# A transformer block of windowed attention and a gated feed-forward part: one gate weight split a unit sooner, the first norm done in halves by two engines, low-rank products with the high part first

## The diff under test

One more weight chunk, `("pair", 1)`, is split in the last unit of the attention, behind that unit's exponentials (ACT) and its probabilities (DVE), instead of after the attention. Of the first block's rows ACT now normalises columns 0 to 255 and DVE columns 256 to 511 in a new function `norm_right`; TensorE waits for both before it turns them. `low_rank` issues three products of y's high part before it waits for the low part, and has the same number of matmuls as before. In the first steps of the feed-forward part the turn and the split of the first gate come ahead of the turn and the split of block 1's y.

```diff
--- before.py
+++ after.py
@@ -127,7 +127,7 @@
 
 
 FIRST_CHUNKS = {-1: LEAD + 3}
-SPLIT_LIMITS = {-1: 6, 0: 2, 1: 2, 2: 2, 7: 2, UNITS - 1: 1}
+SPLIT_LIMITS = {-1: 6, 0: 2, 1: 2, 2: 2, 7: 2, UNITS - 1: 2}
 AFTER_FILL = [0, 1, 0, 1, 1, 0, 0]
 WHOLE_FILL = ("q", LEAD)
 
@@ -309,7 +309,7 @@
 
         rows_added, stats_done, moments_done, var_done, pow_done = (
             sem("rows_added"), sem("stats_done"), sem("moments_done"), sem("var_done"), sem("pow_done"))
-        centred, half_scaled = sem("centred"), sem("half_scaled")
+        centred, half_scaled, right_normed = sem("centred"), sem("half_scaled"), sem("right_normed")
         newton_done, rstd_done, factors_done, normed, last_normed = (
             sem("newton_done"), sem("rstd_done"), sem("factors_done"), sem("normed"), sem("last_normed"))
         y_turned, y_hi_done, y_split = sem("y_turned"), sem("y_hi_done"), sem("y_split")
@@ -595,6 +595,7 @@
 
                 pe.wait_ge(normed, b + 1)
                 if b == 0:
+                    pe.wait_ge(right_normed, 1)
                     pe.wait_ge(o_split, UNITS)
                 else:
                     pe.wait_ge(y_split, b)
@@ -616,16 +617,20 @@
             def low_rank(b):
 
                 chunk, cols = ("lora_a", 0), slice(b * P, (b + 1) * P)
-                pe.wait_ge(y_split, b + 1)
+                pe.wait_ge(y_hi_done, b + 1)
                 pe.wait_ge(w_split, plain_no(chunk) + 1)
                 if b == 0:
                     pe.wait_ge(pt_split, UNITS)
                 else:
 
                     pe.wait_ge(g_split, 1)
+                to, factors = ps_low[:, cols], [w(chunk, slice(k * P, (k + 1) * P))[0] for k in range(KD)]
+                for k in range(KD - 1):
+                    pe.matmul(to, factors[k], y(k, cols)[0], start=k == 0, stop=False)
+                pe.wait_ge(y_split, b + 1)
                 for k in range(KD):
-                    mm = stacked_sums(ps_low[:, cols], w(chunk, slice(k * P, (k + 1) * P))[0], y(k, cols), k == 0, k == KD - 1)
-                mm.then_inc(low_done, 1)
+                    pe.matmul(to[0:WHOLE, :], factors[k][:, 0:WHOLE], y(k, cols)[1], start=False, stop=False)
+                pe.matmul(to, factors[KD - 1], y(KD - 1, cols)[0], start=False, stop=True).then_inc(low_done, 1)
 
             def b_cols(t, p, tiles=1):
 
@@ -661,10 +666,10 @@
                             at = (p * KD + k) * P
                             three(to, w(chunk, slice(at, at + P)), y(k, slice(0, OWN)), k == 0, False)
                         mm = pe.matmul(to, b_cols(i, p), low_stack[:, :], start=False, stop=True)
+                    if p == 0 and 0 < i < PAIRED:
+                        turn_g(i - 1)
                     if p == 0 and i == 1:
                         turn_y(1)
-                    if p == 0 and 0 < i < PAIRED:
-                        turn_g(i - 1)
                 mm.then_inc(up_done, 1)
 
             def turn_g(i):
@@ -835,8 +840,8 @@
 
             def norm_rows(call):
                 act.wait_ge(factors_done, call + 1)
-                b = call % BLOCKS
-                act.activation(rows[:, b, :], rows[:, b, :], ACT.Identity, bias=neg_mean[:, call:call + 1],
+                b, cols = call % BLOCKS, slice(0, DIM if call else HALF)
+                act.activation(rows[:, b, cols], rows[:, b, cols], ACT.Identity, bias=neg_mean[:, call:call + 1],
                                scale=rstd[:, call:call + 1]).then_inc(normed, 1)
 
             def split_y(b):
@@ -903,18 +908,17 @@
             act.wait_ge(const_set, 1)
             act.activation(warm[:, :], minus_half[:, :], ACT.Silu)
 
-            for chunk in STEP_SPLITS[0][:2]:
-                split_w(chunk)
+            split_w(STEP_SPLITS[0][0])
             split_o(UNITS - 1)
             norm_rows(0)
             split_y(0)
             low_hi(0)
-            for chunk in STEP_SPLITS[0][2:]:
+            for chunk in STEP_SPLITS[0][1:]:
                 split_w(chunk)
             norm_rows(1)
             gate_curve(0)
+            gate_hi(0)
             split_y(1)
-            gate_hi(0)
             gate_curve(1)
             low_hi(1)
             for i in range(1, HT):
@@ -1141,6 +1145,11 @@
                 dve.wait_ge(rstd_done, call + 1)
                 dve.scalar_tensor_tensor(out=neg_mean[:, col], in0=moments[:, call, 0:1], scalar=-1.0, in1=rstd[:, col],
                                          op0=ALU.mult, op1=ALU.mult).then_inc(factors_done, 1)
+
+            def norm_right():
+
+                dve.tensor_scalar(rows[:, 0, HALF:DIM], rows[:, 0, HALF:DIM], moments[:, 0, 0:1], rstd[:, 0:1], ALU.subtract, ALU.mult)\
+                    .then_inc(right_normed, 1)
 
             def add_part():
 
@@ -1238,24 +1247,24 @@
                     split_w(chunk)
             split_o(UNITS - 2)
             split_pt(UNITS - 1)
-            split_w(STEP_SPLITS[0][0])
             add_rows(0)
             row_stats(0)
             variance(0)
             split_o(UNITS - 1)
             factors(0)
-            split_w(STEP_SPLITS[0][1])
+            norm_right()
+            split_w(STEP_SPLITS[0][0])
             split_y(0)
             add_rows(1)
             row_stats(1)
             low_lo(0)
             variance(1)
             factors(1)
-            for chunk in STEP_SPLITS[0][2:]:
+            for chunk in STEP_SPLITS[0][1:]:
                 split_w(chunk)
             make_gate(0)
+            split_g(0)
             split_y(1)
-            split_g(0)
             make_gate(1)
             low_lo(1)
             for i in range(1, HT):
```

## The computation

```
x = layernorm(x + attn(x) @ wo)      # 32 query heads, 8 key heads, window of 128, rope, softmax
h1 = x @ w1.T + 2 * (x @ A1.T) @ B1.T
h3 = x @ w3.T + 2 * (x @ A3.T) @ B3.T
g = silu(h1) * h3
x = layernorm(x + g @ w2.T + 2 * (g @ A2.T) @ B2.T)   # float32; x: 2 x 1024 x 512, hidden 1376, rank 16
```

## Where the time went without the edit

| what | value |
|---|---|
| time, median of 3 runs | 242.63 us (242.62 to 243.02) |
| profiled execution: its own time | 242.78 us |
| profiled execution: span of the slowest core | 241.1 us (cores 239.6 to 241.1) |
| granted TensorE clock, mean by core | 0.993 to 0.999 |
| PE busy | 232.0 us (96%) |
| DVE busy | 184.1 us (76%) |
| ACT busy | 151.9 us (63%) |
| POOL busy | 123.4 us (51%) |
| chain that ended last | PE 90%, ACT 2%, DVE 2%, issue 2%, DMA 2%, POOL 1% |
| PE's waits of over 0.1 us, all | 1.5 us for `ones`, 1.0 for ACT `rows` L839, 0.7 for ACT `x_hi`, 0.2 for DVE `w_lo` |

### Its profile

The page is one execution under the profiler, slowest core; times in us unless marked ns, Lnnn a source line. Parts: engine busy times, 40 slices in busy tenths (PEclk is TensorE's granted clock), DMA queues, the critical chain, the costliest instruction groups (busy, mean ns, idle before and its releaser), DMA issues.

```text
span 241.1 us, 4284 instructions; the slowest of 8 cores (239.6 to 241.1 us)
## 1 busy us (share of the span) xinstructions
PE 232.0 (96%) x1529; PEld 210.9 (87%) x1529; DVE 184.1 (76%) x281; ACT 151.9 (63%) x328; POOL 123.4 (51%) x126
## 2 busy tenths in 40 slices
PE   6999999999999999999999999999989999999990
PEld 2899999998998998998989999988869989999980
DVE  1568698889899989888988977877576468588664
ACT  3466877786777697596677676556724346666442
POOL 0037988899799579775985948523300000000003
PEclk9999999999999999999999999999999999999998
DMA  7998377153544534344536400499941147970002
GB/s 142 298 279 268 99 191 205 44 178 113 147 149 161 174 114 140 141 154 154 165 99 190 160 0 4 126 251 292 273 158 31 58 144 223 227 215 5 1 0 87
DMA packets 12117, 35.30 MB, mean 146 GB/s; under 512 B 1472, under 2 KB 1856, under 8 KB 12096
## 3 DMA queue, kind: packets, MB, share of 16 engines
q1 hardware_dynamic: 11952, 34.90, 48.9%
q10 hardware_dynamic: 144, 0.13, 0.2%
HBM read 34.50 MB, written 0.52 MB: 145 GB/s over the span
## 4 chain that ended last, share of the span: by engine, by line
PE 90%; ACT 2%; DVE 2%; issue 2%; DMA 2%; POOL 1%; ACTq 0%; POOLq 0%
PE ps_proj L433 11%; PE ps_proj L435 11%; PE ps_proj L434 11%; PE ps_scores L543 7%; PE ps_outs L434 7%; PE ps_outs L435 7%; PE ps_outs L433 7%; PE ps_pt L553 3%; PE ps_proj L519 3%; PE ps_o L433 3%; PE ps_o L435 3%; PE ps_o L434 3%; PE ps_scores L433 2%; PE ps_scores L434 2%; PE ps_scores L435 2%
## 5 line engine op out<-in xcount | busy, mean ns | idle before, releaser
L1023 DVE TENSOR_TENSOR w_lo<-w_raw,w_hi 128x1024 fp32r<-128x1024 f32 (+1 forms) x51 | 71.5, 1414 | 8.5 <-ACT w_hi L784 8.3
L784 ACT ACTIVATE w_hi<-w_raw 128x1024 fp32r<-128x1024 f32 (+2 forms) x56 | 51.5, 941 | 3.4 <-DMA w_raw<-weights 3.0
L950 POOL TENSOR_TENSOR swapped<-swapped,cos_sin 128x512 f32<-128x512 f32 (+1 forms) x24 | 30.9, 1289 | 35.9 <-ACT swapped L805 35.9
L433 PE MATMUL ps_proj<-x_hi,w_hi 128*128 128x256 f32 (+1 forms) x120 | 36.2, 301 | 0.0
L434 PE MATMUL ps_proj<-x_lo,w_hi 128*128 128x256 f32 (+1 forms) x120 | 34.8, 290 | 0.0
L435 PE MATMUL ps_proj<-x_hi,w_lo 128*128 128x256 f32 (+1 forms) x120 | 34.7, 289 | 0.0
L819 ACT ACTIVATE probs<-ps_scores,neg_max 128x128 f32<-128x128 f32 x64 | 22.7, 366 | 18.7 <-DVE neg_max L1092 18.6
L984 POOL TENSOR_TENSOR rstd<-var_eps,minus_half 128x1 f32<-128x1 f32 x3 | 1.7, 556 | 60.9 <-DVE var_eps L1130 60.9
L976 POOL TENSOR_SCALAR_AFFINE_SELECT masked<-pt_hi 128x512 fp32r<-128x512 f32 x32 | 25.5, 819 | 12.8 <-ACT pt_hi L826 12.8
L966 POOL TENSOR_TENSOR q_rot<-by_cos,swapped 128x512 f32<-128x512 f32 x16 | 30.1, 1880 | 2.4 <-DVE by_cos L1069 0.3
L433 PE MATMUL ps_outs<-w_hi,o_hi 128*128 128x512 f32 x62 | 24.6, 397 | 0.0
(11 more groups left out here) (204 smaller groups left out, 624.7 us busy)
## 6 DMA issues: line engine op xcount, KB each, us to landing
w_raw<-weights SPq DMA_DIRECT2D x41, 512.0 KB, 3.8
w_raw<-weights SPq DMA_DIRECT2D x12, 256.0 KB, 3.8
w_raw_more<-weights SPq DMA_DIRECT2D x5, 512.0 KB, 8.0
w_raw_more<-weights SPq DMA_DIRECT2D x7, 320.0 KB, 4.8
x_raw<-x_cols SPq DMA_DIRECT2D x4, 384.0 KB, 6.4
w_raw<-weights SPq DMA_DIRECT2D x4, 320.0 KB, 7.0
w_raw_more<-weights SPq DMA_DIRECT2D x3, 256.0 KB, 5.6
rows<-x_rows SPq DMA_DIRECT2D x1, 512.0 KB, 3.5
```

The source lines that it names most:

```text
L433: pe.matmul(out_, a[0], b[0], start=start, stop=False)
L784: act.activation(w_hi[:, split_slot(chunk), 0:wide], raw_of(chunk, slice(0, wide)), ACT.Copy).then_inc(w_hi_done, 1)
L950: pool.tensor_tensor(part, part, table, ALU.mult).then_inc(by_sin_done, 1)
L1023: dve.tensor_tensor(out_, full, hi, ALU.subtract).then_inc(done, 1)
```

## Forecast, written ahead of the run

TensorE was taken to set the pace, standing still twice where the change acts; 0.36 (norm) + 0.1 (first low-rank product) + 0.24 (second) = 0.7 us gave 241.9 us, range 241.3 to 242.6.

## Measured

New time over old: 0.9967, so close to no change.

The changed kernel takes 241.75 us (median) where the kernel before took 242.47 us beside it: a ratio of 0.9967, 95% interval 0.9956 to 0.9977, so 0.33% or 0.80 us faster; the medians themselves differ by 0.72 us. The forecast was 241.9 us. Each median comes from 20 runs; one run of the changed kernel, at 273.13 us, was in a slower state in which the cores of one die show a lower granted clock, and it is left out of the ratio.

A forecast was written before the change was run, and what follows sets the result against it.

The forecast's parts named there:

- A new stall of about 0.5 us in front of block 0's output product: Last attention unit: the added DVE subtraction delays the last unit but one's o_lo from 169.75 to near 170.5, stalling TensorE.
- Moving the split brings the factors forward by next to nothing: Block 0's norm: the last o_lo, begun at 175.53 ahead of the factors, cannot begin earlier, so the early split gains almost nothing.
- Halving the norm pays 0.36 us: Block 0's norm: 0.81 us becomes about 0.45 by estimate, so y is turned near 177.7 instead of 178.06.
- need not wait for y_lo, a further 0.15 us, of which the gate's turn may take half back: First low-rank product: starting before y_lo gains 0.15 us; the gate's turn, now first and barely ready, may take half.
- The second low-rank product gains its 0.24 us: Second low-rank product: it started 0.36 us behind the matmul ahead where 0.12 us is usual; that 0.24 us is regained.
- Behind it the gain arrives whole: After the second low-rank product: TensorE is saturated to the end, so the summed 0.7 us arrives whole.
- The rival that the early split brings nearly all: Early split: block 0's sum no longer queues behind 1.23 us of subtraction; alone it gives 0.5 to 0.7 us.

## Review

### Why the prediction was right in its sum, with several terms mis-sized

The main cause of the measured 0.33% (241.75 against 242.47 us) is that TensorE stands still less at the joint between the attention and the feed-forward part, with the same work before and after. Counted from the turn of the last attention unit's probabilities, from which all places in this section are counted, it reaches the third up product 0.74 us sooner (19.19 instead of 19.93 us; medians of eight cores). Two things make it up in equal shares. Block 0's rows come 0.37 us sooner to their turn: 0.21 us by the halves, 0.16 us by the early split. The other 0.37 us are gained between that turn and the third up product (10.80 us before, 10.43 after) by the new order of the low-rank products' matmuls and of the turns together. Each order put back alone lost less, 0.19 us for the products' and 0.06 us for the turns'; no run put back both. The prediction's sum was 0.7 us. That it came out is in part luck: too much for the halves and nothing for the early split cancel, and so do too little for the first low-rank product and too little for what the gate's turn takes back.

**A new stall of about 0.5 us in front of block 0's output product: right.** The subtraction moved ahead of an o_lo (the low part of an attention output) which TensorE took up 0.3 us after it ended. TensorE's product started 0.44 us later within the stage, and what follows it 0.54 us later.

**"Moving the split brings the factors forward by next to nothing": wrong, 0.16 us.** The step that failed was that the last o_lo sets the start of the factors of the norm. Its place was indeed unmoved, 6.61 us before and 6.62 us after. But before the change it was not what the factors waited for. In the trace of core 7 they began at 176.30, where o_lo had ended at 176.21 and POOL's inverse root at 176.27, and the root hangs on the sum:

```profile
175.70 0.57 POOL L984 TENSOR_TENSOR rstd<-var_eps,minus_half 128x1 f32<-128x1 f32 x1 [3.08 <-DVE var_eps L1130]
```

```profile
176.30 0.27 DVE L1136 TENSOR_SCALAR newton<-var_eps,rstd 128x1 f32<-128x1 f32 x1
```

After the change the root ends at 7.18 and the factors begin at 7.23, directly behind o_lo. That o_lo did not move is itself two effects that offset each other: before, it stood behind the sum's chain in DVE's list, its high part being ready 0.5 us earlier; after, it waits for that high part, which the new stall has delayed by 0.52 us. With the sum 0.18 us sooner the factors came 0.16 us sooner, until o_lo became the limit in its turn. The kernel before with the early split alone showed that 0.16 us at the turn of the rows, and a time not to be told from that of before (0.9995, 0.9979 to 1.0011). Two releasers that end within 0.1 us of each other must both be priced.

**"Halving the norm pays 0.36 us": the mechanism right, the size wrong, 0.21 us.** I took half of the columns for 0.45 us by estimate from 0.81 us. The row says 0.60 us: 256 columns fewer take only 0.21 us off, so by estimate from the two rows some 0.39 us (0.60 less 0.21) do not depend on the columns. With the norm undivided and the rest kept, ACT's row went back to 0.81 us and 0.22 us were lost (ratio 0.9976). The Trainium skill, page "VectorE: DVE Perf Modes", section "The TRN2 errata — SBUF-src ops pay a fixed extra latency per instruction", says that ScalarE and VectorE operations reading SBUF pay a fixed extra cost per instruction, which weighs less as the operand grows. The trace agrees in that it has a fixed part, with 0.60 and 0.81 us at 256 and 512 columns; no run here shows how much of it is owed to reading SBUF. The errors in this term and the one before it cancel by luck: 0.37 us were forecast as 0.36.

**The first low-rank product "need not wait for y_lo, a further 0.15 us, of which the gate's turn may take half back": right in kind, both sizes low.** It starts 0.19 us sooner against y's turn and takes 0.10 us less (0.73 instead of 0.84 us), 0.30 us in all where 0.15 were forecast. The 0.10 us had not been counted: behind a wait the first matmul step is longer, 0.16 us instead of 0.06. The gate's turn took back 0.19 us, where about 0.07 were forecast, so what is left is 0.11 us, close to the 0.1 forecast.

**"The second low-rank product gains its 0.24 us": 0.26 us, and paid for.** Counted from the turns it starts 0.18 us sooner, and without a wait ahead it takes 0.08 us less (0.73 instead of 0.81 us). The second product had waited for the gate's low part (ended at 187.90 on core 7; y's low part at 187.56, the product at 188.04), which shares its bank, and turning the gate first closed that gap:

```profile
186.87 0.69 DVE L1023 TENSOR_TENSOR y_lo<-ps_o,y_hi 128x512 fp32r<-128x512 f32 x1 [1.42 <-ACT y_hi L847]
187.48 0.42 DVE L1023 TENSOR_TENSOR g_lo<-ps_pt,g_hi 128x256 fp32r<-128x256 f32 x1
```

The products' order does a small part here: with it put back the product started 0.04 us behind its usual step, waiting for y's low part, and took 0.84 us. And the gate was not ready, so its turn waited 0.19 us. With the old order of the turns and the rest kept, the product started at 18.44 us instead of 18.46 and the kernel lost only 0.06 us by the trace (ratio to before 0.9976, 0.9959 to 0.9993). With the old order of the products and the rest kept, the trace lost 0.19 us (0.9975, 0.9951 to 0.9998): 0.30 us at the first product and 0.09 us at the second, less the 0.19 us for which the gate's turn then no longer waited.

**Behind it the gain arrives whole: right.** From the third gate's turn to the end it took 47.22 us before and 47.20 us after.

**What was not in the prediction: the early place of the subtraction is better than the obvious later one, its stall notwithstanding.** The same subtraction 2.2 us later, in DVE's idle time, removed TensorE's stall of 0.44 us and lost more: the subtraction then ran beside POOL's masks, a pair of which took 2.29 instead of 1.22 us, TensorE waited 0.80 us for them, and the kernel was no faster than before the change (0.9995, 0.9976 to 1.0014).

How far the times alone carry this: the parts are 0.1% of the time each, and the intervals of single runs (0.15 to 0.25% to either side) overlap. The rival that the early split brings nearly all falls by times too, since with the split put back the kernel was still faster than before (0.9973, 0.9957 to 0.9988); the sizes of the parts rest on the traces of eight cores. Not settled: why some cores step through the matmuls of the first up products 0.17 us quicker than others, which no run was made for.

### What to carry to other kernels

Before pricing the removal of an operation from a wait, list every releaser that ends close to the last one, and what each hangs on; here two within 0.1 us decided whether a term was 0 or 0.16 us. Splitting a short ScalarE operation over two engines gains only the part that grows with the columns, so take the fixed part from two rows of different sizes first. Removing a wait of TensorE can be worth more than its idle time, since the first matmul step behind it was longer too (by 0.08 to 0.10 us here). Before filling an idle stretch of VectorE with an operation that takes both inputs from SBUF, look at what GpSimd reads in that stretch and what TensorE wants from it: here a split of a weight placed there cost more than the stall it removed.

### What the runs showed of the hardware

- A VectorE subtraction with both inputs in SBUF (128 x 1024, 1.22 us) holds up GpSimd's mask operations, which read SBUF: a pair of masks took 2.29 us instead of 1.22, on all eight cores, while VectorE's own time was unchanged. The Trainium skill, page "SBUF — State Buffer", section "Who interferes with whom", says that VectorE with two SBUF inputs contends with a GpSimd instruction that reads SBUF, and that the later one blocks until the first has ended. By that rule, the trace agrees: the second mask began about when the subtraction did, and the extra 1.07 us are close to its 1.22 us. The kernel before had it already: its pair of masks at 107.19 took 2.20 us beside such a subtraction, while pairs beside `pt_lo` and `o_lo`, which take one input from PSUM, took 1.22 us (163.91, 170.22).
- TensorE's products of 128 columns step by 0.11 us with a stationary operand of 128 columns and by 0.085 us with one of 96, whether the two shapes alternate or are grouped. The first step is 0.06 us where nothing is waited for and 0.13 to 0.16 us behind a wait; eight of them take 0.73 us in the first case and 0.81 to 0.84 us in the second.
- The same 39 matmuls of 256 columns, without a wait and at a granted clock of 1.0, took 4.65 us on most cores and 4.48 us on some (one of eight in the kernel before, four of eight with the early split alone, three of eight, by their steps, with the low-rank products in the old order, none in the changed kernel). The step of single matmuls is then 0.11 us more often than 0.12.
- ScalarE's scaling with a bias, SBUF to SBUF, took 0.60 us at 256 columns and 0.81 us at 512; VectorE's counterpart took 0.41 us at 256 columns.
